# A perceiver layer on one core: the last batch's scores and the tail in one planned order per engine, with normalisations on ScalarE

## The edit

`tail_order` goes away. `LAST_PLAN` writes out, for each engine by itself, the order of the last batch's steps (`s`, `r`, `p`, `e`) and of the tail's stages; the third number of a TensorE stage is the PSUM bank. OT, X1 and parts of XN, XT and V of the first tiles now stand between the last batch's steps. A fourth number would be a count of filler matmuls (`warm`) ahead of the stage; no entry of the plan has one.

The normalisations XN and QN become `Identity` activations on ScalarE, with `rstd` as scale and `-mean * rstd` as bias; GpSimd computes the latter with two more small operations. YN stays on VectorE. In SG, two reciprocals of 64x64 into the block-diagonal `aT` become one reciprocal of 128x64 in place and two copies by ScalarE.

```diff
-LAST_LO = [i for i in range(26) if i % 3 != 1 or i > 22]
+LAST_LO = [0, 2, 4, 6, 7, 9, 11, 13, 14, 16, 18, 20, 21, 23, 24, 25]
...
+LAST_PLAN = {
+    "PE": (
+        "s:0 s:1 OT:0:6 s:2 OT:1:4 s:3 s:4 p:0 s:5 p:1 s:6 p:2 s:7 p:3 s:8 p:4 s:9 p:5 s:10 p:6 s:11 p:7 "
+        "p:8 s:12 s:13 p:9 p:10 s:14 p:11 s:15 OT:2:6 s:16 s:17 p:12 p:13 p:14 X1:0:6 s:18 s:19 p:15 p:16 "
+        "s:20 p:17 s:21 X1:1:6 s:22 p:18 p:19 p:20 p:21 s:23 s:24 X1:2:4 s:25 XT:0:6 p:22 p:23 p:24 V:0:6 "
+        "p:25 XT:1:5 QK:0:7 OT:3:0 QK:1:6 X1:3:0 XT:2:7 V:1:1 QT:0:2 QK:2:7 S2:0:1 QT:1:2 XT:3:1 V:2:0 "
...
+    "ACT": (
+        "s:0 s:1 s:2 s:3 s:4 s:5 s:6 s:7 s:8 s:9 s:10 s:11 OT:0 s:12 s:13 s:14 s:15 OT:1 OT:2 s:16 s:17 "
+        "s:18 s:19 s:20 s:21 s:22 XN:0 s:23 s:24 s:25 XT:0 XN:1 e XT:1 XN:2 OT:3 QN:0 XT:2 QT:0 QN:1 XN:3 "
...
+    "DVE": (
+        "r:0 r:2 r:4 r:6 r:7 r:9 r:11 r:13 r:14 r:16 X1:0 r:18 r:20 r:21 X1:1 r:23 r:24 r:25 X1:2 e V:0 "
+        "QK:0 QK:1 X1:3 V:1 QK:2 SG:0 V:2 SG:1 QK:3 V:3 X2:0 X2:1 YN:0 SG:2 GA:0 SG:3 RK:0 X2:2 YN:1 YN:2 "
...
+    "POOL": (
+        "r:1 r:3 r:5 r:8 r:10 r:12 r:15 r:17 r:19 X1:0 XB:0 r:22 X1:1 ON:0 XB:1 X1:2 XB:2 QK:0 QK:1 X1:3 "
+        "XB:3 QK:2 QK:3 X2:0 X2:1 X2:2 X2:3 "),
+}
+
+
+def plan_of(engine):
+    return [(w[0],) + tuple(int(n) for n in w[1:]) for w in (word.split(":") for word in LAST_PLAN[engine].split())]
...
+        tail_banks = {f"{w[0]}{w[1]}": w[2] for w in plan_of("PE") if len(w) > 2}
+        uses = list(tail_banks)
+        powers = {e: [f"{w[0]}{w[1]}" for w in plan_of(e) if w[0] in ("X1", "QK", "X2")] for e in ("DVE", "POOL")}
...
+            for s in plan_of(engine):
+                if s[0] in ("s", "r", "p"):
+                    step((s[0].upper(), s[1]), 7, None, 1, 0)
+                elif s[0] == "e":
+                    step(("E",), 7, None, 1, 0)
+                else:
+                    tail(s[0], s[1], s[3] if len(s) > 3 else 0)
...
             def tail(stage, t):
-                if (stage, t) in norm_stages:
-                    k = norm_stages.index((stage, t))
-                    at = {"X1": slice(4 + t, 5 + t), "QK": slice(8 + 2 * t, 10 + 2 * t), "X2": slice(16 + t, 17 + t)}[stage]
-                    pool.wait_ge(ve_ready, k + 1)
-                    pool.tensor_tensor(out=rstd[:, at], in0=rstd[:, at], in1=minus_half[:, at], op=ALU.pow)\
+                at = {"X1": slice(4 + t, 5 + t), "QK": slice(8 + 2 * t, 10 + 2 * t), "X2": slice(16 + t, 17 + t)}
+                if stage in at:
+                    w, k = at[stage], powers["POOL"].index(f"{stage}{t}")
+                    pool.wait_ge(ve_ready, powers["DVE"].index(f"{stage}{t}") + 1)
+                    if stage != "X2":
+                        pool.tensor_scalar(minus_mean[:, w], mv[:, w, 0], -1.0, None, ALU.mult).then_inc(nm_step, 1)
+                    pool.tensor_tensor(out=rstd[:, w], in0=rstd[:, w], in1=minus_half[:, w], op=ALU.pow)\
                         .then_inc(rstd_ready, 1)
-                if stage == "X1":
-                    pool.wait_ge(*done(f"x1{t}"))
+                    if stage != "X2":
+                        pool.wait_ge(rstd_ready, k + 1)
+                        pool.wait_ge(nm_step, sum(p[:2] != "X2" for p in powers["POOL"][:k + 1]))
+                        pool.tensor_tensor(out=minus_mean[:, w], in0=minus_mean[:, w], in1=rstd[:, w], op=ALU.mult)\
+                            .then_inc(nm_ready, 1)
+                elif stage == "XB":
+                    pool.wait_ge(*done(f"X1{t}"))
                     pool.tensor_tensor(out=x1b[:, t, :], in0=x1[:, t, :], in1=vec[:, 4, :], op=ALU.add)\
                         .then_inc(x1b_ready, 1)
+                elif stage == "ON":
+                    pool.wait_ge(st_ready, HALVES * B)
+                    for p in range(2):
+                        pool.memset(v3[p][:, :, 16:17], 1.0).then_inc(v3_ones, 1)
...
+            def copied(stage, n, dst, src, **scale):
+
+                taken(f"{stage}{n}")
+                gone(act.activation(dst, src, ACT.Copy, **scale), f"{stage}{n}")
...
+                elif stage == "XN":
+                    act.wait_ge(nm_ready, sum(q[:2] != "X2" for q in powers["POOL"][:powers["POOL"].index(f"X1{n}") + 1]))
+                    act.activation(xln[:, n, :], x1[:, n, :], ACT.Identity, scale=rstd[:, 4 + n:5 + n],
+                                   bias=minus_mean[:, 4 + n:5 + n]).then_inc(xln_ready, 1)
...
+                elif stage == "QN":
+                    act.wait_ge(nm_ready, sum(q[:2] != "X2" for q in powers["POOL"][:powers["POOL"].index(f"QK{n}") + 1]))
+                    for m in range(2):
+                        part, k = qk[:, n, D * m:D * m + D], 8 + 2 * n + m
+                        last = act.activation(part, part, ACT.Identity, scale=rstd[:, k:k + 1],
+                                              bias=minus_mean[:, k:k + 1])
+                    last.then_inc(qkn_ready, 1)
...
+                elif stage == "SG":
+                    if n == 0:
+                        act.wait_ge(aT_zero, 1)
+                    act.wait_ge(sg_ready, n + 1)
+                    for b2 in range(2):
+                        rows = slice(64 * b2, 64 * b2 + 64)
+                        last = act.activation(aT[rows, n, rows], sg[rows, n, :], ACT.Copy)
+                    last.then_inc(aT_ready, 1)
...
-            def normed(stage, t, k, src, dst):
-
-                dve.wait_ge(rstd_ready, norm_stages.index((stage, t)) + 1)
-                return dve.tensor_scalar(dst, src, mv[:, k, 0:1], rstd[:, k:k + 1], ALU.subtract, ALU.mult)
...
-                elif stage == "XN":
-                    normed("X1", t, 4 + t, x1[:, t, :], xln[:, t, :]).then_inc(xln_ready, 1)
...
-                elif stage == "QN":
-                    for m in range(2):
-                        part = qk[:, t, D * m:D * m + D]
-                        last = normed("QK", t, 8 + 2 * t + m, part, part)
-                    last.then_inc(qkn_ready, 1)
                 elif stage == "SG":
-                    if t == 0:
-                        dve.wait_ge(aT_zero, 1)
-                    dve.wait_ge(*done(f"s2{t}"))
+                    dve.wait_ge(*done(f"S2{t}"))
                     link(dve.tensor_scalar(sg[:, t, :], sg[:, t, :], 1.0, None, ALU.add))
-                    for b2 in range(2):
-                        rows = slice(64 * b2, 64 * b2 + 64)
-                        last = dve.reciprocal(aT[rows, t, rows], sg[rows, t, :])
-                    last.then_inc(aT_ready, 1)
+                    dve.reciprocal(sg[:, t, :], sg[:, t, :]).then_inc(sg_ready, 1)
...
-            def begin(name):
-
-                sem_, count = done(name)
+            def begin(name, warm):
+
+                free, count = done(name)
                 if count > 1:
-                    pe.wait_ge(sem_, count - 1)
-                return use_bank(name)
+                    pe.wait_ge(free, count - 1)
+                elif tail_banks[name] < 4:
+                    pe.wait_ge(attn_ready, B)
+                else:
+                    pe.wait_ge(m_rows, B)
+                    pe.wait_ge(pj_free, PJ_USES * B + 2)
+                o = use_bank(name)
+                for _ in range(warm):
+                    pe.matmul(o[:, 0:256], ident16[:, :], Wkv[:, 0, 0:256], start=True, stop=True)
+                return o
...
```

More of the change, by code:

```diff
@@ L315, in perceiver_layer, with walk @@
         before_last = schedule(ahead=False)
[L317 to L324, removed]
+        def walk(engine, step, tail):
             def run(steps, b, n, j):
@@ L489, in _ @@
             pool.memset(aT[:, :, :], 0.0).then_inc(aT_zero, 1)
[L490 to L495, removed]
+            for s in plan_of("POOL"):
+                if s[0] == "r":
+                    probs_rest(pool, 7, s[1], 1, lo_pool)
+                else:
+                    tail(*s[:2])
         @block.scalar
@@ L545, in tail @@
                 elif stage == "GZ":
[L546 to L553, removed]
+                    copied("GZ", n, xs[:, p, :, half], use_bank(f"GZ{n}")[:, 0:128]
+                           .rearrange("p (c n) -> p c n", c=2))
+                elif stage == "SE":
+                    copied("SE", n, selT[half, p, :], use_bank(f"SE{n}")[half, 0:128])
+                elif stage == "KA":
+                    taken(f"KA{n}")
                     for h in range(8):
[L555 removed]
+                        last = act.activation(kblk[n][0][:, h, :], use_bank(f"KA{n}")[:, 0:128], ACT.Copy,
                                               scale=hmask[:, h:h + 1])
[L557 removed]
+                    gone(last, f"KA{n}")
                 elif stage == "Q3":
[L559 to L561 removed]
+                    copied("Q3", n, q3T[:, n, :, :], columns("Q3", n, 2))
                 elif stage == "V3":
@@ L635, in step @@
                                    ACT.Copy).then_inc(vlo_copied, 1)
-            walk(step, 2)
+            walk("ACT", step, tail)
         @block.vector
```

(119 more changed lines are left out.)

207 lines of the change are left out of this document (78 added, 129 removed), and 9 rows, old and new, of the table LAST_PLAN.

## The computation

```python
x = x + xattn(layernorm(x), ctx_1024)        # 16 heads of 16, softmax over 1601 keys, then @ W_proj + b_proj
x = x + attn(layernorm(x))
x = x + ffn(layernorm(x))

def attn(x):                                  # per batch, 64 rows
    q, k, v = x @ Wq.T + bq, x @ Wk.T + bk, x @ Wv.T + bv
    a = sigmoid(layernorm(q) @ layernorm(k).T / 16 - log(64))
    return ((a @ v) @ Wo.T + bo) * layerscale

def ffn(x):                                   # per batch: the 32 rows of 64 with the highest gate
    gate = sigmoid((x @ Wg)[..., 0])
    _, idx = top_k(gate, 32)
    s = x[idx]
    o = softmax_attention(s @ Wq, s @ Wk, s @ Wv, heads=16) @ Wo
    return zeros.at[idx].set(o * gate[idx])
```

## Baseline

| | before |
|---|---|
| median of three runs | 432.54 us |
| the profiled execution: time / span | 432.43 us / 430.5 us |
| TensorE matmul busy | 374.2 us (87%) |
| VectorE busy | 340.2 us (79%) |
| ScalarE busy | 228.0 us (53%) |
| GpSimd busy | 204.9 us (48%) |
| granted TensorE clock, mean | 0.948 |

### Profiler output for the unedited kernel

How to read it: one execution, slowest core, us unless ns; L and a number is a source line. 1 busy time by engine, 2 the same in 40 slices (tenths; PEclk the granted TensorE clock), 3 DMA queues, 4 the chain that set the end, 5 groups by cost and what they waited for, 6 DMA issues and landing times.

```text
span 430.5 us, 10716 instructions
## 1 busy us (share of the span) xinstructions
PE 374.2 (87%) x4360; PEld 268.7 (62%) x4360; DVE 340.2 (79%) x737; ACT 228.0 (53%) x469; POOL 204.9 (48%) x193
## 2 busy tenths in 40 slices
PE   1896879999999999999999999999997977874977
PEld 1343336776867677677667767776776754563855
DVE  3545967997998799799889988997897857958453
ACT  2442247557656755765676577557656841130440
POOL 2590215873693488169547816960474624202000
PEclk9996999999999999999999999999998879988597
DMA  8476955125604640660445056203600000000001
GB/s 307 165 195 154 332 198 137 39 77 161 144 7 155 139 93 12 201 153 23 154 110 121 2 179 150 59 3 87 145 3 2 2 2 0 2 0 1 2 2 50
DMA packets 15161, 40.51 MB, mean 94 GB/s; under 512 B 3780, under 2 KB 5444, under 8 KB 15108
## 3 DMA queue, kind: packets, MB, share of 16 engines
q1 hardware_dynamic: 14456, 38.78, 32.0%
q0 software_dynamic: 384, 0.79, 0.8%
q10 hardware_dynamic: 272, 0.26, 0.2%
HBM read 18.04 MB, written 0.52 MB: 43 GB/s over the span
## 4 chain that ended last, share of the span: by engine, by line
DVE 47%; PE 41%; ACT 5%; issue 4%; DMA 1%; POOL 1%; DVEq 0%; POOLq 0%
DVE unit_max L834 26%; PE pj L1096 16%; DVE probs_lo L361 5%; DVE v_stack L828 5%; PE bank L1035 3%; PE acc_banks L1057 3%; PE max_banks L1110 3%; DVE k_lo L823 2%; PE pj L891 2%; PE max_banks L891 2%; PE bank L891 2%; DVE neg_max_hilo L841 2%; ACT probs L585 2%; PE acc_banks L891 1%; PE bank L1067 1%
## 5 line engine op out<-in xcount | busy, mean ns | idle before, releaser
L361 POOL TENSOR_TENSOR probs_lo<-probs 128x512 f16<-128x512 f32 x120 | 133.0, 1113 | 115.9 <-ACT probs L585 113.6
L585 ACT ACTIVATE probs<-bank 128x512 f32<-128x512 f32 (+1 forms) x208 | 123.3, 596 | 63.9 <-PE bank L1035 62.9
L834 DVE TENSOR_REDUCE unit_max<-max_banks 128x1 f32<-128x401 f32 x256 | 133.7, 566 | 9.0 <-PE max_banks L1110 8.7
L1110 PE MATMUL max_banks<-k_stack,q_stack 96*128 96x401 f16 x256 | 87.4, 345 | 11.2 <-DVE unit_max L834 7.1
L361 DVE TENSOR_TENSOR probs_lo<-probs 128x512 f16<-128x512 f32 (+1 forms) x88 | 72.7, 835 | 15.5 <-ACT probs L585 15.4
L1035 PE MATMUL bank<-q_stack,k_stack 98*128 98x128 f16 (+1 forms) x832 | 82.2, 222 | 1.4 <-ACT q_stack L627 1.1
L1057 PE MATMUL acc_banks<-v_stack,probs 128*128 128x65 f16 (+1 forms) x832 | 73.4, 193 | 3.4 <-DVE probs_lo L361 1.9
L1060 PE MATMUL acc_banks<-v_stack,probs_lo 128*128 128x33 f16 (+1 forms) x832 | 70.3, 179 | 0.0
L1035 PEld LDWEIGHTS bank<-q_stack,k_stack 98*128 98x128 f16 (+1 forms) x832 | 60.2, 100 | 14.3 <-ACT q_stack L627 1.3
L1057 PEld LDWEIGHTS acc_banks<-v_stack,probs 128*128 128x128 bf16 (+1 forms) x832 | 61.8, 98 | 8.8 <-DVE probs_lo L361 2.9
L1096 PE MATMUL pj<-w_kv_hi,ctx 128*128 128x256 f16 (+1 forms) x208 | 58.1, 279 | 5.6 <-DVE k_lo L823 5.0
(11 more groups left out here) (208 smaller groups left out, 431.2 us busy)
## 6 DMA issues: line engine op xcount, KB each, us to landing
ctx<-ctxT SPq DMA_DIRECT2D x8, 1601.0 KB, 6.8
k_stack<-k_hi SPq DMA_DIRECT2D x128, 100.1 KB, 2.2
k_stack<-k_lo SPq DMA_DIRECT2D x64, 100.1 KB, 2.2
w_attn_sb<-w_attn SPq DMA_DIRECT2D x1, 1024.0 KB, 7.7
w_ffn_sb<-w_ffn SPq DMA_DIRECT2D x1, 1024.0 KB, 10.1
vectors<-vecs SPq DMA_DIRECT2D x1, 896.0 KB, 5.5
q_stack_all<-k_stack SPq DMA_DIRECT2D x12, 64.0 KB, 3.0
q_stack_all<-k_stack POOLq DMA_DIRECT2D x12, 64.0 KB, 2.8
```

The costliest lines, as they stand in the source:

```text
L361: eng.tensor_tensor(out=Plo[0:kn, g, :], in0=P32[0:kn, g, :], in1=P32[0:kn, g, :].bitcast(bf16)[:, 1::2], op=ALU.subtract).then_inc(done, 1)
L585: act.activation(P32[0:kn, g, :], bank[i % 2][0:kn, :], ACT.Exp, bias=EXP_SHIFT, scale=EXP_SCALE).then_inc(exp_done, 1)
L834: dve.tensor_reduce(m2[:, u // 4, u % 4:u % 4 + 1], ab2[:, u % 2, 0:UW], AX.X, ALU.max)\
L1110: pe.matmul(ab2[:, u % 2, 0:UW], Qcur[nb][0:96, g, :, :].rearrange("p h q -> p (h q)"), Ks[nb][0:96, g, a:a + UW], start=True, stop=True). ...
```

## Measured

The edit saved 4.0% of the run time.

The kernel after takes 414.92 us (median of five runs, 414.02 to 418.42); its ratio to before is 0.9597 (95% interval 0.956 to 0.9634), 17.6 us less. The profiled execution is the slowest of the five: 418.42 us, span 416.6 us, mean granted clock 0.959; the others lie at 414.02 to 415.36 us with clocks of 0.967 to 0.975. In it the last batch's scores also begin 2.7 us later than in the profile before (330.84 against 328.11 us), ahead of anything that was changed. So the two traces are compared by stretches counted from that point: the *scores* go to the end of the last `attn_out`, the *tail* from there to the end of the last `OU` on VectorE.

The account below looks back on a forecast made before the run. No engine was taken to be full: the tail is a chain hopping between TensorE and VectorE. From 432.5 us, 9 off for the front, 3 added to the scores and 8 off the remaining tail gave about 419 us, range 408 to 429.

Parts of the forecast that it names:

- The front of three tiles: Behind the last batch's scores: OT, X1 and normalisation of three tiles move beside the scores; 9 us off, 3 us added.
- VectorE and GpSimd would gain little there: In the last batch's scores: VectorE and GpSimd gain little; GpSimd takes ten of the low halves instead of eight.
- The rest of the tail gets 8 us shorter: Remaining 67.9 us of the tail: tiles at different stages fill TensorE's 19 us idle, VectorE is relieved; 8 us off.
- The clock stays near 0.8: Last batch's scores and tail: without filler work, TensorE's granted clock stays near 0.8.
- Half of the reciprocals' 4.4 us are saved: Tail: reciprocals cost VectorE 4.4 us, and one per tile saves half; counted within the 8 us.
- VectorE is relieved by moving the normalisations: Tail: eight QN normalisations take 2.7 us off VectorE, the four of XN half as much; within the 8 us.
- No filler matmuls are made: Whole plan: every TensorE entry gives only a bank, so the optional fillers are zero.
- The way to a slower kernel that was named: Scores grow by 6.2 us, badly fitting orders break up TensorE's tail at clock 0.65; 436 us, slower given 0.06.
- the second term: Remaining 67.9 us of the tail: fewer reciprocals, moved normalisations and tiles at different stages together take 8 us off.

## Looking back

### Why the prediction was right, and where it was not

The forecast was 419 us with a range of 408 to 429, from a sum of -9, +3 and -8 us; measured were 414.92 us, 0.9597 of before (0.956 to 0.9634). The direction and the range held. The main cause of the gain is the order of the work: with the new order alone, and every operation on its old engine, the kernel took 422.18 us (0.973 of before); with only the moves between engines, in the old order, 431.16 us (0.9949). That is some 12 us for the order and 2 us for the moves; the rest of the 17.6 us, about 4 us, comes only with both together. The order stands here for all that the written-out plan brings: no run separates the sequence of the stages from the PSUM banks given out by hand and from the stages that were taken apart.

- *The front of three tiles (output transpose, projection, its normalisation) leaves the path behind the last batch's scores: 9 us off that tail, 3 us added to the scores.* Right, and near in size. Held back until after the scores, in the otherwise new kernel, it made the tail 67.4 instead of 56.2 us and the scores 24.5 instead of 27.4 us, and the kernel took 422.28 us: a net of 8 us in the profiles and 6 us by the ratios (0.9737 against 0.9597), where 6 were forecast. Put beside the scores alone, in the kernel before, it brought 8 us (425.87 us), but by another way than the forecast has it: the last tile's ranking (the step that picks the 32 rows of each batch) came 73.8 us after the scores began, against 74.2, and nearly all of the gain stood behind it, as the first two tiles were ranked early. TensorE's idle time in the scores went from 5.2 to 3.1 us. That VectorE and GpSimd would gain little there was wrong for GpSimd: its busy time in the scores went from 11.8 to 19.3 us, VectorE's from 18.2 to 21.1.
- *The rest of the tail gets 8 us shorter, with tiles at different stages filling TensorE's idle time.* Too small: this term is what was mis-sized, and its 8 us had been taken off for several things at once, without a sum. With the front held back the kernel was still at 0.9737 of before, 11.4 us. That staggering is the reason fits the traces, but no run has the staggering by itself: the tiles' rankings had ended within 4 us of each other, all at 46.9 to 50.8 us after the scores; in the kernel after, the first ends at 21.6 us and the last at 33.8 us, and TensorE's longest wait in the tail, for VectorE's gate values, went from 5.82 to 2.62 us, its idle time there from 16.8 to 9.3 us.
- *The clock stays near 0.8.* Wrong, and it bears on the term above, which counted only on idle time to be filled and operations to be saved. Scores and tail together got 16.6 us shorter in the two profiles; TensorE's idle time there fell by 9.6 us, and its busy time for the same 848 matmuls by 7.0 us, from 78.3 to 71.3. The granted clock was 0.98 in the first 26.6 us of the tail, and 0.85 over the whole of it (0.81 before) in the profiled execution; the mean over the whole kernel was 0.959 there and 0.967 to 0.975 in the four faster ones, against 0.948 before. In the first 19 us of the tail no wait of TensorE is now over 0.41 us, where waits of 1.68 and 2.57 us had stood at its start and within its first 10 us, and the clock there had been 0.71. What a wait can cost showed in the run with the new order and the work on its old engines: TensorE stood for 2.34 us beside the scores, and the product after it took 2.02 us instead of 1.08, near the step between the two clock levels (1.2 and 2.4 GHz); the granted clock was 1.00 before that wait and 0.56 in the 3.2 us after it. The Trainium skill, TensorE: Matmul & The Clock Gate, section "HAM oscillation — how this bites in real kernels", tells of a kernel whose waits for DMA between bursts of matmuls bring the clock down again and again, and advises to restructure it so that the clock stays up. This trace agrees, with a wait for VectorE in place of one for DMA.
- *Half of the reciprocals' 4.4 us are saved.* By VectorE's durations, yes (2.2 us); as a part of the gain, no. With two reciprocals per tile again and no copies the kernel took 413.94 us (0.9554), no slower than the whole change. The prediction counted what VectorE saves and left out eight copies of 0.25 us and one more handover between engines on each tile's path.
- *VectorE is relieved by moving the normalisations.* Relief was the wrong word for it. The same operations in number and size, put back on VectorE with no one waiting for them, cost 0.3% (416.88 us, 0.9625); the new order with normalisations and reciprocals really back in VectorE's queue cost 1.3% (422.18 us, 0.973). Where others wait for them, the normalisations cost about 1% more. VectorE's waits for GpSimd's power are little of it, 1.0 us in all. Up to the last ranking that kernel needed 5.6 us more than the one with the idle load, and 4.1 us of these were TensorE taking longer for the same matmuls, at a lower clock; the 2.34 us stand-still beside the scores, with half the clock behind it, is one place where this begins. The cause of the whole 1% isn't shown, and another placing of the normalisations was not tried.
- *No filler matmuls are made*, though the change brings the means for them. Right: 4360 matmuls in both.

The way to a slower kernel that was named (scores longer by 6.2 us, the clock at 0.65) did not come: the scores grew by 4.1 us and the clock in the tail rose. The total came out 4 us below the forecast, as the second term was too small and the gain in clock was not in the sum: the tail shrank by 20.7 us instead of 17. The scores grew by 4.1 us instead of 3, and so a part of the misses cancelled, which was luck.

### What to carry to other kernels

When a kernel ends in a chain of small dependent stages, first take those whose inputs are ready early and put them into the idle places of the dense phase ahead, then let the tiles run at different stages; here the whole change was worth 17.6 us of 432.5, some 12 us of it by the new order without the engine moves, and only 2 us by the engine moves without the order. Filling TensorE's long waits can pay twice: here 9.6 us came as less idle time of TensorE and 7.0 us as less busy time for the same matmuls, with a higher granted clock. Don't count a move to another engine by the busy time that it takes off: 7 us less of VectorE work in the tail brought 1.2 us there in the old order, and work put back that nobody waits for cost 0.3% in the new one.

### What the runs showed of the hardware that I had not expected

GpSimd's tiny operations can take much longer beside VectorE's large ones. In the kernel after, the power on one column took 0.97 us at 350.49 us, begun while VectorE made low halves from two f32 operands (until 351.0 us), and 0.56 us at 356.62 us, while it made none; the multiplication by -1 ahead of it took 0.66 and 0.22 us:

```profile
349.85 0.66 POOL L465 TENSOR_SCALAR minus_mean<-mean_var 128x1 f32<-128x1 f32 x1
350.49 0.97 POOL L466 TENSOR_TENSOR rstd<-rstd,minus_half 128x1 f32<-128x1 f32 x1
...
356.44 0.22 POOL L465 TENSOR_SCALAR minus_mean<-mean_var 128x1 f32<-128x1 f32 x1 [0.42 <-DVE rstd L708]
356.62 0.56 POOL L466 TENSOR_TENSOR rstd<-rstd,minus_half 128x1 f32<-128x1 f32 x1
```

The Trainium skill, GPSIMD Engine Reference, section "Specifications", says that GpSimd's SBUF interfaces are shared with VectorE and contended for by VectorE instructions with two SBUF inputs. These rows agree with it; no run here takes VectorE's work away to show that it is the cause. The stages that now stand beside the scores pay a price that the same stages do not pay in the tail.

It goes both ways, and in the two pairs of large operations shown here it is the one that begins second that takes longer. In the run with the new order and the work on its old engines both engines begin a low half at nearly the same time; VectorE, a little ahead, takes 0.68 us and GpSimd 1.56:

```profile
340.50 0.68 DVE L361 TENSOR_TENSOR probs_lo<-probs 128x512 f16<-128x512 f32 x1
340.52 1.56 POOL L361 TENSOR_TENSOR probs_lo<-probs 128x512 f16<-128x512 f32 x1 [0.49 <-ACT probs L594]
```

At 347.13 us GpSimd is 0.11 us ahead and takes 1.08 us, and VectorE's low half takes 1.52. That one lies in the 2.34 us for which TensorE stood still.
